# A decoder layer on eight cores: the attention front batch by batch, scores on opposite row halves, new orders on all engines

**Profiler page.** How to read it: one execution, slowest core, us unless ns; L and a number is a source line. 1 busy time by engine, 2 the same in 40 slices (tenths; PEclk the granted TensorE clock), 3 DMA queues, 4 the chain that set the end, 5 groups by cost and what they waited for, 6 DMA issues and landing times.

```text
span 153.1 us, 3449 instructions; the slowest of 8 cores (149.1 to 153.1 us)
## 1 busy us (share of the span) xinstructions
PE 136.5 (89%) x1360; PEld 95.5 (62%) x1365; DVE 100.6 (66%) x244; ACT 93.8 (61%) x181; POOL 75.3 (49%) x83
## 2 busy tenths in 40 slices
PE   6519926999999999999999999999999999778983
PEld 2217826886666688677677777786767657445551
DVE  2765028485548875657938937645884799989862
ACT  2225603334569877768895568455577486889960
POOL 1156905300655864547557474452543876725330
PEclk9995997899999999999999999999999999999999
DMA  4999665970000489000000800000000000000112
GB/s 132 253 265 228 94 186 87 294 316 11 4 0 2 141 137 137 4 0 4 2 0 4 268 6 4 0 4 0 0 2 4 0 0 4 0 0 0 41 34 69
DMA packets 8656, 10.49 MB, mean 68 GB/s; under 512 B 1312, under 2 KB 7456, under 8 KB 8512
## 3 DMA queue, kind: packets, MB, share of 16 engines
q1 hardware_dynamic: 7680, 9.41, 24.3%
q10 hardware_dynamic: 960, 0.85, 2.2%
HBM read 9.21 MB, written 1.05 MB: 67 GB/s over the span
## 4 chain that ended last, share of the span: by engine, by line
PE 72%; DMA 8%; DVE 6%; SPq 5%; ACT 5%; issue 3%; DVEq 0%; ACTq 0%
PE bank L377 8%; DMA nan_col<-in_mask_t 8%; PE bank L442 7%; PE bank L438 7%; PE bank L406 6%; PE bank L479 5%; PE bank L409 4%; PE bank L412 3%; PE bank L366 3%; PE bank L430 3%; PE bank L505 3%; PE bank L545 2%; PE bank L432 2%; PE bank L435 2%; PE bank L460 2%
## 5 line engine op out<-in xcount | busy, mean ns | idle before, releaser
L1243 POOL TENSOR_TENSOR p_lo<-p_full,p_hi 128x512 f16<-128x512 f32 x32 | 37.5, 1172 | 44.4 <-ACT p_full L718 44.4
L716 ACT ACTIVATE p_hi<-bank 128x512 f16<-128x512 f32 x32 | 19.1, 597 | 22.6 <-PE bank L442 22.3
L940 DVE TENSOR_REDUCE neg_max<-bank 128x4 f32<-128x512 f32 x32 | 21.6, 686 | 15.0 <-PE bank L409 9.0
L718 ACT ACTIVATE p_full<-bank 128x512 f32<-128x512 f32 x32 | 18.9, 592 | 0.0
L438 PEld LDWEIGHTS bank<-nm_t,head_bits 32*128 32x128 bf16 x128 | 7.1, 93 | 11.3 <-issue 11.3
L438 PE MATMUL bank<-nm_t,head_bits 32*128 32x128 bf16 x128 | 12.5, 217 | 0.0
L377 PE MATMUL bank<-q_parts,pick 128*128 128x128 f16 x128 | 8.9, 225 | 4.0 <-DVE q_parts L1212 4.0
L377 PEld LDWEIGHTS bank<-q_parts,pick 128*128 128x128 f16 x128 | 7.5, 100 | 4.8 <-issue 4.2
L894 ACT CAST stack_self<-bank 128x512 f16<-128x512 f32 x8 | 4.7, 590 | 8.5 <-PE bank L377 8.5
L479 PE MATMUL bank<-wo,yt 128*128 128x256 f32 x32 | 9.0, 404 | 1.0 <-ACT yt L722 1.0
L1288 POOL TENSOR_TENSOR c<-c,gate 128x512 f32<-128x512 f32 x5 | 6.5, 1319 | 5.5 <-DVE gate L1017 5.5
(11 more groups left out here) (188 smaller groups left out, 379.4 us busy)
## 6 DMA issues: line engine op xcount, KB each, us to landing
ffn_b<-in_up SPq DMA_DIRECT2D x1, 1024.0 KB, 11.5
w_raw<-in_gate SPq DMA_DIRECT2D x1, 1024.0 KB, 13.5
stack_cross<-parts_k SPq DMA_DIRECT2D x8, 128.0 KB, 4.8
w_raw<-in_down SPq DMA_DIRECT2D x1, 1024.0 KB, 5.2
x<-in_x SPq DMA_DIRECT2D x2, 256.0 KB, 3.9
pick<-in_pick SPq DMA_DIRECT2D x1, 512.0 KB, 7.7
ctx_t<-in_ctx_t SPq DMA_DIRECT2D x1, 512.0 KB, 10.4
wo<-in_wo SPq DMA_DIRECT2D x2, 256.0 KB, 8.9
```

What stands on the lines that cost most here:

```text
L716: nc.scalar.activation(p_hi[:, g * HG:(g + 1) * HG, :], rows, ACT.Exp)
L718: nc.scalar.activation(p_full[g % 2][:, :, :], rows, ACT.Exp).then_inc(exp_done, 1)
L940: nc.vector.tensor_reduce(neg_max[:, g * HG:(g + 1) * HG], s_bank[g % 2][:, :].rearrange("p (h t) -> p h t", t=T), AXX, ALU.max, negate=Tr ...
L1243: nc.gpsimd.tensor_tensor(p_lo[:, g * HG:(g + 1) * HG, :], p_full[g % 2][:, :, :], p_hi[:, g * HG:(g + 1) * HG, :], ALU.subtract).then_inc ...
```

**Timings so far.**

- time, median of 3 (lowest, highest): 154.79 us (153.49, 157.18)
- profiled execution, span of its slowest core, core 6 (all cores 149.1 to 153.1): 153.1 us
- TensorE busy: 136.5 us (89%), 1360 matmuls
- VectorE, ScalarE, GpSimd busy: 100.6, 93.8, 75.3 us
- chain of waits: TensorE 72%, DMA 8%, VectorE 6%, sync engine's queue 5%, ScalarE 5%
- granted TensorE clock, mean of the core: 0.978

**Task.**

```python
x = x + self_attention(layernorm(x), Wq, Wk, Wv, Wo)      # causal, 16 heads of 16, softmax(q k^T / 4) v
x = x + cross_attention(layernorm(x), ctx, mask, side)    # k = ctx Wk + bk; v = k Wv + bv; logits = q k^T + side (+ mask)
h = act_quant(layernorm(x))                               # rows rounded to 8 bits by their largest magnitude
gate, up = silu(h @ ternary(w_gate).T), h @ ternary(w_up).T     # ternary: round(w / mean|w|) clipped to -1, 0, 1
x = x + act_quant(gate * up) @ ternary(w_down).T
# x: (32, 128, 256) float32; w_gate, w_up: (1024, 256); w_down: (256, 1024)
```

**Change tried.** Nearly the whole program is rewritten; what is computed stays. The points, with the core of the diff:

- Layer norm, turning, q, k, v are done for one batch at a time in plain fp32, and the cross keys and values in plain fp32 too. The splits of weights, h and ctx are gone.
- The two halves of the heads lie on rows 0 to 63 and 64 to 127. Their score products alternate, into two banks; a pass is 8 heads (4 of each half). The maximum products (`head_cols`) and the causal mask are given on both halves as well. Picking uses 64-row, 256-column products.
- One exponential is computed per score (f32). Its leading part is the upper 16 bits read as bf16; the rest is still made by GpSimd. A head has four value products.
- Banks are given out by a table (`AREAS`, `USES`), and all engines' orders are written out one by one. The constant tile's products are gone.
- Inputs are laid out on the host so that DMAs are contiguous; batch 0 of x is loaded first; the three FFN matrices have buffers of their own.

```diff
-            def width_major(w, data, first, done, tiles, rests_done=None):
-                products = [(wp, dp, k) for wp, dp in PASSES for k in range(KT)]
-                        last = nc.tensor.matmul(bank[first + mt][:, :], w_split[w][wp][:, k, mt * P:(mt + 1) * P],
-                                                data[dp][:, k, :], start=(s == 0), stop=(s == len(products) - 1))
+            def channels(weight, out, data, done):
...
+                        last = nc.tensor.matmul(out[:, mt * T:(mt + 1) * T], weight[:, k, mt * P:(mt + 1) * P], data(k),
+                                                start=(k == 0), stop=(k == KT - 1))
...
-                            last = nc.tensor.matmul(banks[k][:, j * T:(j + 1) * T], pick[:, which, j, s, :], src[:, s, k, :],
+                        for r in range(2):
+                            rows = slice(r * R, (r + 1) * R)
+                            last = nc.tensor.matmul(bank[first + r][:, jj * 256:(jj + 1) * 256], pick[rows, which, jj, s, :],
+                                                    parts_of(n, s, b)[rows], start=(s == 0), stop=(s == 1))
...
             def turned_scores(u, p):
...
+                for j in range(H4):
+                    for half in range(H2):
+                        rows = slice(half * R, (half + 1) * R)
+                        nc.tensor.matmul(out[half][:, j * T:(j + 1) * T], head_cols[rows, p * H4 + j, :], nm_t[u % 2][rows, :],
+                                         start=False, stop=False, skip_group_check=True)
+                for j in range(H4):
+                    for half in range(H2):
+                        last = nc.tensor.matmul(out[half][:, j * T:(j + 1) * T], stack_of(u, 1, half, p * H4 + j),
+                                                stack_of(u, 0, half, p * H4 + j), start=False, stop=(j == H4 - 1),
+                                                skip_group_check=True)
...
-                nc.scalar.activation(p_hi[:, g * HG:(g + 1) * HG, :], rows, ACT.Exp)
-                nc.scalar.activation(p_full[g % 2][:, :, :], rows, ACT.Exp).then_inc(exp_done, 1)
+                nc.scalar.activation(p_full[i % NBUF][:, half * H4:(half + 1) * H4, :], per_head(bank[2 + half]), ACT.Exp).then_inc(exp_done, 1)
...
-                    nc.tensor.matmul(out, p_hi[:, hd, :], vh, start=True, stop=False)
-                    nc.tensor.matmul(out, p_hi[:, hd, :], vl, start=False, stop=False)
-                    last = nc.tensor.matmul(out, p_lo[:, hd, :], vh, start=False, stop=True)
+                    products = [(pp, s) for pp in (leads[:, hd, :], rests[:, hd, :]) for s in range(2)]
+                    for m, (weights, s) in enumerate(products):
+                        last = nc.tensor.matmul(out, weights, vs[:, u % B, n, s, :], start=(m == 0), stop=(m == len(products) - 1))
...
-            pe.wait_ge(filler_set, 1)
-            keep_clock(bank[5], 11)
-            pe.wait_ge(ident_in, 16)
-            turn_rows()
+            turn_rows(0)
+            keys(0)
+            self_values(0)
+            queries(0)
+            turn_rows(1)
+            picks("k1", 0)
+            picks("q1", 0)
...
+            turned_scores(3, 0)
+            turn_query_rows(1)
+            weighted_values(2, 1)
+            plain_scores(4, 1)
+            turned_scores(3, 1)
```

More of the change, by code:

```diff
@@ L73 @@
[L73 to L83, removed]
-def is_cross(u):
[L87 to L96, removed]
+WIDE = ("k2", "v2", "gate", "up", "cT")
+NBUF = 2
+ON_POOL = ((0, 0), (1, 0), (2, 0), (3, 0))
+ON_VECTOR = ((0, 1), (1, 1), (2, 1), (3, 1))
@@ new lines @@
+PICKS_ON_DVE = (("k1", 0), ("q1", 0))
+AREAS = {
+    "rows": (5,),
+    "q": (6,),
+    "k": (7,),
+    "v": (5,),
+    "pick": (0, 1),
+    ("pick", "k1", 0): (2, 3),
+    "k2": (6,),
+    ("k2", 1): (7,),
+    "v2": (6,),
+    ("v2", 1): (7,),
+    "plain": (0, 1),
+    ("plain", 0, 1): (2, 3),
+    "turned": (2, 3),
+    "nmT": (0,),
+    "yT": (5,),
+    "wo": (5,),
+    "qT": (7,),
+    "q2": (6,),
+    "wsum": (7,),
+    "fT": (7,),
+    ("fT", 2): (0,),
+    ("fT", 3): (2,),
+    "gate": (6,),
+    ("gate", 2, 0): (0,),
+    ("gate", 2, 1): (0,),
+    ("gate", 3, 0): (2,),
+    "up": (7,),
+    ("up", 2, 0): (1,),
+    ("up", 2, 1): (1,),
+    ("up", 3, 0): (3,),
+    "cT": (6,),
+    ("cT", 0, 1): (7,),
+    ("cT", 1, 1): (7,),
+    ("cT", 2, 0): (0,),
+    ("cT", 2, 1): (1,),
+    ("cT", 3, 0): (2,),
+    ("cT", 3, 1): (3,),
+    "down": (6,),
+    ("down", 2): (0,),
+}
@@ L99, in wait @@
+IDENT, IDENT_SW, CAUSAL, CAUSAL_SW, TURNED, TURNED_SW = (P * j for j in range(6))
+HEADS = 6 * P
+BITS = HEADS + H8
+def is_cross(u):
+    return u >= B
 def wait(eng, sem, value):
@@ L133, in build @@
[L133 to L140, removed]
@@ L160, in build @@
[L160 to L165, removed]
+        x, h = sb("x", [P, B, D], F32), sb("h", [P, B, D], F32)
+        h_t = sb("h_t", [P, B, KT, T], F32)
@@ L182, in build @@
[L182 to L189, removed]
@@ new lines, in picks_out, with picks_on_dve, picks_on_act, turned_products_out @@
+        def picks_out(pe, n, b):
+            pe.wait_ge(pick_act[n], picks_on_act(n, b))
+            wait(pe, pick_dve[n], picks_on_dve(n, b))
+        def picks_on_dve(n, b):
+            return sum((n, i) in PICKS_ON_DVE for i in range(b + 1))
+        def picks_on_act(n, b):
+            return 2 * (b + 1) - picks_on_dve(n, b)
+        def turned_products_out(pe, b, half):
+            if (b, half) == (B - 1, 1):
+                pe.wait_ge(ct_last, 1)
+            else:
+                pe.wait_ge(ct_ready, 2 * b + half + 1)
@@ new lines, in free, with products_ready @@
+        def free(pe, kind, *i):
+            mine = USES.index((kind,) + i)
+            seen = []
+            for col in area(kind, *i):
+                past = [use for use in USES[:mine] if col in area(*use)]
+                if past and past[-1] not in seen:
+                    seen.append(past[-1])
+            for use in seen:
+                evacuated(pe, *use)
+        def products_ready(eng, b, j):
+            if (b, j) in ON_POOL:
+                eng.wait_ge(c_pool, before(ON_POOL, (b, j)) + 1)
+            else:
+                eng.wait_ge(c_vector, before(ON_VECTOR, (b, j)) + 1)
@@ new lines, in turn_rows @@
+            def turn_rows(b):
+                pe.wait_ge(ln_h, b + 1)
+                if b == 0:
+                    pe.wait_ge(ident_in, 16)
+                free(pe, "rows", b)
+                out = columns("rows", b)
+                for k in range(KT):
+                    last = nc.tensor.transpose(out[:, k * T:(k + 1) * T], h[:, b, k * P:(k + 1) * P], ident[:, :])
+                last.then_inc(t_ps, 1)
+            def channels(weight, out, data, done):
+                for mt in range(KT):
+                    for k in range(KT):
+                        last = nc.tensor.matmul(out[:, mt * T:(mt + 1) * T], weight[:, k, mt * P:(mt + 1) * P], data(k),
+                                                start=(k == 0), stop=(k == KT - 1))
+                last.then_inc(done, 1)
@@ new lines, in cross_keys, with cross_values @@
+            def cross_keys(mt):
+                if mt == 0:
+                    pe.wait_ge(c_in, 16)
+                    pe.wait_ge(w_in["wk2"], 16)
+                free(pe, "k2", mt)
+                for kk in range(KT):
+                    last = nc.tensor.matmul(columns("k2", mt), w["wk2"][:, kk, mt * P:(mt + 1) * P], ctx_t[:, kk, :],
+                                            start=(kk == 0), stop=(kk == KT - 1))
+                last.then_inc(k2_ps, 1)
+            def cross_values(j):
+                if j == 0:
+                    pe.wait_ge(k2_full, KT)
+                    pe.wait_ge(w_in["wv2"], 16)
+                free(pe, "v2", j)
+                for i in range(2):
+                    tok = slice((2 * j + i) * T, (2 * j + i + 1) * T)
+                    for kk in range(KT):
+                        last = nc.tensor.matmul(columns("v2", j)[:, i * D:(i + 1) * D], k_full[:, kk, tok], w["wv2"][:, kk, :],
+                                                start=(kk == 0), stop=(kk == KT - 1))
+                last.then_inc(v2_ps, 1)
@@ new lines, in masks @@
+            def masks(out, natural, swapped, first_bottom):
+                for half in ((1, 0) if first_bottom else (0, 1)):
+                    first = half == (1 if first_bottom else 0)
+                    cols = slice(0, T) if first else (slice(0, R) if first_bottom else slice(R, T))
+                    for i in range(2):
+                        rows = slice(i * R, (i + 1) * R)
+                        mask, one = (natural, IDENT) if i == half else (swapped, IDENT_SW)
+                        nc.tensor.matmul(per_head(out[i])[:, :, cols], bf[rows, one:one + P],
+                                         over_heads(bf[rows, mask + cols.start:mask + cols.stop]),
+                                         start=first, stop=False, skip_group_check=True)
```

(347 more changed lines are left out.)

1624 lines of the change are left out of this document (734 added, 890 removed), and 5 rows, old and new, of the table USES.

**Estimate beforehand.** TensorE was taken to bound the middle, other waits the front. Terms 15.7 + 6 + 7 - 3.3 - 5 = 20 us put the profile at about 133; with 6 us back as waits, 141 us against 154.8 timed, range 130 to 151.

**After the run.** New time over old: 0.8946, so faster.

The changed kernel takes 136.38 us (136.16 to 137.66, 4 runs) against 154.14 us in the runs made beside it: ratio 0.8946, 95% interval 0.8854 to 0.9039. It is 10.5% faster. The prediction was 141 us, with a range of 130 to 151.

What follows compares the result with a forecast made beforehand.

Steps and rivals of the forecast that it cites:

- That TensorE bounds the middle: Middle of the kernel, 95 to 110 us: TensorE busy all 15 us, so TensorE time removed there is end time.
- The overlap of the halves: 64-row score and maximum products, 31 us over eight units: interleaved on opposite row halves, half is saved, minus 15.7 us.
- Picking, 6 us: Picking of the 12 stacks, priced at 12 us: wider products in halves should save 6 us.
- The mask wait at the start, 7 us: Front: the 12.39 us mask DMA wait leaves the path, so the dense stretch can start some 7 us earlier.
- That one exponential fewer is off the path: ScalarE: one exponential fewer relieves that engine but is off the path; no gain was counted.
- The added value products, 3.3 us: TensorE: 128 more value products at about 0.03 us each add 3.3 us.
- The front's 5 us of plain fp32: Front's five projections in plain fp32: about 20 us where split passes and their like come to 15, plus 5.
- The 6 us of new waits: 6 us come back: single-buffered banks for turned scores, batch 0's serial start at lower clock, dependent tail hardly shortened.
- That leaving out the constant products would cost clock at the start: Serial start of batch 0: without filler products it runs at the lower clock; part of the 6 us of waits.
- The case in which it would be slower, 159 us: Halves don't overlap and the front's clock stays low: 22 us of gain gone, added costs stay; slower's chance 0.07.

**Why the time fell by about 16 us, and where the prediction was right and wrong.**

The main cause: the 64-row score, maximum and mask products of the two head halves run at the same time, because they stand in one burst with no 128-row product between them. Eight such products, four on each half, take 0.23 us, as four on one half did. With the passes built bank by bank again (mask or bias as a 128-row product, then the products of one half, then the same for the other), and nothing else undone, the changed kernel took 155.37 us where it takes 136.38. That is 19.0 us, more than the whole gain, and 1.9% slower than the kernel before: the rest of the rebuild, taken together, is worth nothing without it.

**That TensorE bounds the middle: right.** It was busy for 15 of 15 us there before and for 14.6 to 15.0 of each 15 us after, from 50 to 95 us. Dropping one value product in four gave 2.0 to 2.5 us.

**The overlap of the halves, put at 15.7 us: the mechanism was right, the term was mis-sized.** The prediction took half of the time of the 64-row products. The distances in the timelines give more. A turned and a plain pass of eight heads together took 3.0 us before in a self unit and 3.7 in a cross unit; they take 1.4 and 2.6 now, 1.6 and 1.1 us less for each of 8 self and 8 cross passes: 22 us. What the halving missed is, first, that the causal mask runs on both halves too, and, second, that a burst pays about 0.09 us whenever the next product uses another number of rows: four products took 0.24 us where the form stayed and 0.33 where it changed. Half the bursts means fewer changes, and so does giving the maximum products on 64 rows like the scores, where they had 32. The bank-by-bank kernel puts all of this back but the 32 rows. There a turned and a plain pass took 3.0 us in a self unit and 3.95 in a cross unit, 1.6 and 1.3 us more than in the changed kernel, 23 us over all passes, of which 19.0 reached the end. An estimate from these distances: three bursts in each of 16 passes lose 0.22 us of overlap, 10.6 us; about 80 more changes of form at 0.09 us, 7.2 us; the masks and products that run longer right behind a change, the rest. The shares weren't measured apart. The Trainium skill, "TensorEngine Tiling (Array Packing)", section Key Properties, says that different tiles can load weights and multiply in parallel, and that changing the tiling mode drains the engine; this trace agrees on both, with eight products in 0.23 us and 0.09 us for a change. The order inside the burst hardly matters: with the four products of one half in front of the four of the other the kernel took 137.14 us, 0.8 more.

**Picking, 6 us: right in size.** Bringing a stack into place took 16 products and 0.89 to 1.00 us; it takes 8 in about 0.54 us, 12 times, about 5 us. The price came from another row than the one named for it: 3.13 us for 32 products would make 18.8 us of the 12 stacks and not 12; the later stacks of the same chain, at 0.89 to 1.00 us each, make the 12. No run isolates this term.

**The mask wait at the start, 7 us: the step that failed.** The prediction read a 12.39 us DMA wait in the chain of the slowest core and took 7 us of the gain from it. That wait is in the chains of two cores of eight, and on the slowest, where it was longest, it kept TensorE idle for 4.0 us only and put the core 3.5 us behind the others. Moving the mask work out of the way in the kernel before left 152.29 us beside 152.7, no difference. The start did come forward by 6.7 us, for another reason: batch 0 is loaded, normalised and projected while the rest of x is still on its way. Holding it back until all of x had landed moved the first turned score product from 26.5 to 30.2 us and cost 2.8 us. The other part of the 6.7 us wasn't tested; part of it is only moved, since the projections of later batches now stand between score passes.

**That one exponential fewer is off the path: wrong.** In the old rhythm it was hidden. In the new one the turned scores have a single pair of banks and TensorE comes back for it sooner; with the second exponential put back the kernel took 142.53 us, 6.2 us more. The lighter ScalarE is a condition of the gain, not an extra. Dropping the exponential from the kernel before, and nothing else, wasn't tried; TensorE had no wait for an exponential there.

**The added value products, 3.3 us: right in kind, a little dear.** Removing them gave 2.0 to 2.5 us.

**The front's 5 us of plain fp32** weren't isolated. The four 128-column products of a batch's queries, eight instructions in the trace, take 1.0 us at the higher clock, as priced.

**The 6 us of new waits: 4.1 us are seen in the tail,** whose length grew from 26.7 to 30.8 us. The reason named, dependence, is only half of it. Busy time behind the last turned product, TensorE, weight loads, VectorE, ScalarE, GpSimd, first the slowest core of before and then that of after:

```profile
126.80:153.00 26.20, 20.51 (x151) 12.91 (x154) 20.46 (x54) 18.27 (x35) 10.77 (x13) 1.00 0.06 22
```

```profile
104.30:134.40 30.10, 19.04 (x168) 12.46 (x170) 23.32 (x61) 19.34 (x36) 9.77 (x11) 1.00 0.06 19
```

VectorE has 2.9 us more to do there, probably as attention runs ahead of its FFN work and leaves more of it for the end. That VectorE sets the tail was read, not tested.

**That leaving out the constant products would cost clock at the start: no such difference is seen.** With or without them, products at the start take about twice their later time, as at the lower of the two levels (1.2 and 2.4 GHz). Before, core 4 shows a granted clock of 0.67 from 10 to 20 us, right behind those products, and its products speed up at about 17 us. After, the rows show a granted clock of 1.00 there, but the first keys take twice as long as the second ones, and the short times begin at about 15 us:

```profile
8.08 2.04 PE L416 MATMUL bank<-h_t,wk 128*128 128x128 f32 x8 [1.52 <-DMA wk<-in_wk]
...
17.45 1.05 PE L416 MATMUL bank<-h_t,wk 128*128 128x128 f32 x8
```

What does show is a dip later on: from 30 to 36 us the slowest core of after reads 0.74, behind a stretch in which TensorE stood for 1.75 us, and picking a stack took 0.97 us there. The other seven cores read 1.00.

**The case in which it would be slower, 159 us,** doesn't follow from its own terms: without the 22 us of overlap and picking, the sum of 141 becomes 163. With the passes built bank by bank, and the overlap gone, 155.37 us were measured.

That the total came out near is in part luck. The main term was 3 to 6 us too small, the failed one was made up by another gain at the same place, and the sum started from a slow time, 154.8 us, and a core 3.4 us behind the median. The gain forecast was 14 us; it is 16.

**What to carry to other kernels.**

Put products that use 64 rows on both row halves and keep them in one burst; the order inside hardly mattered here (0.8 us), while 128-row products between the halves cost the whole overlap and two changes of form for each pass. Read a term that rests on one core's chain of waits in the chains of the other cores before it goes into a sum, and take from it the time that the bounding engine stood, not the length of the transfer. When the bounding engine gets faster, what was hidden on the next engine has to shrink with it, or its time comes back.

**What the hardware showed that wasn't expected.**

- Two bursts of four products on different row halves overlap even when all four of one half are issued first: eight starts in 0.23 us in both orders.
- A VectorE operation can stand as long as a GpSimd one runs. The normalising of 256 columns takes 0.40 us alone and 1.35 us beside a GpSimd multiplication, in the tail and on the chain of waits. The timelines of VectorE and of GpSimd in the changed kernel:

```profile
110.73 0.40 DVE L1202 TENSOR_SCALAR h<-x,row_mv,row_rstd 128x256 f32<-128x256 f32 x1
...
115.01 1.35 DVE L1202 TENSOR_SCALAR h<-x,row_mv,row_rstd 128x256 f32<-128x256 f32 x1
```

```profile
114.94 1.27 POOL L1460 TENSOR_TENSOR c<-c,gate 128x512 f32<-128x512 f32 x1
```

The GpSimd instruction ends at 116.21, the VectorE operation at 116.36. All eight of these operations on that core fit: six begin while a GpSimd instruction on 512 columns runs, take 0.60 to 1.35 us and end about 0.15 us behind it; the two that meet none take 0.40. The Trainium skill, "GPSIMD Engine Reference", section Specifications, says that GpSimd's SBUF interfaces are shared with VectorE, with contention for VectorE instructions in a 2-port performance mode or with two SBUF inputs. The trace agrees that the two contend, and shows the VectorE operation waiting for the whole of the other; it doesn't show in which mode that operation runs. No run moved the one away from the other.
- The granted clock of the rows can read 1.00 at the start while the products take twice their later time.
